# Two layers of gated cross-attention with a ternary feed-forward and a routed one: weight sums, ternary form, query centring and instruction orders moved between engines

**Profiler page.** One profiled execution on the slowest core, in us unless ns is written; L12 is line 12 of the kernel. 1 busy time (PEld: TensorE's weight loads), 2 busy tenths in 40 slices (PEclk: granted clock), 3 DMA queues, 4 the chain that ended last, 5 costly groups with the idle time before them and its releaser, 6 DMA issues.

```text
span 76.6 us, 1563 instructions; the slowest of 8 cores (75.1 to 76.6 us)
## 1 busy us (share of the span) xinstructions
PE 65.0 (85%) x528; PEld 40.5 (53%) x529; DVE 60.0 (78%) x189; ACT 45.8 (60%) x110; POOL 31.9 (42%) x47
## 2 busy tenths in 40 slices
PE   4999996999786998799999985949876999999910
PEld 1436764885555772235888664538642444444600
DVE  1080829979999869997995899996886988999980
ACT  3202016999799999898999986998321066101000
POOL 0020020000039339957358989998002209990000
PEclk9999999999999999999999999999999999999996
DMA  0948962999769980000000000000000000000012
GB/s 9 281 121 291 291 189 86 359 359 366 213 149 287 351 372 21 13 0 0 0 0 0 0 9 0 0 0 0 0 0 0 0 0 0 13 0 0 0 58 79
DMA packets 2779, 7.50 MB, mean 98 GB/s; under 512 B 707, under 2 KB 1491, under 8 KB 2132
## 3 DMA queue, kind: packets, MB, share of 16 engines
q1 hardware_dynamic: 2628, 7.32, 30.2%
q10 hardware_dynamic: 144, 0.09, 0.4%
HBM read 7.15 MB, written 0.26 MB: 97 GB/s over the span
## 4 chain that ended last, share of the span: by engine, by line
PE 49%; DVE 32%; issue 7%; ACT 6%; POOL 1%; DVEq 0%
PE bank L606 14%; DVE e_acc L1209 5%; DVE a0t_probsT L1016 5%; DVE a0t_probs L1008 4%; DVE a1t_row_max L1003 4%; PE bank L466 4%; PE bank L584 3%; PE bank L393 3%; PE bank L424 3%; PE bank L481 3%; PE bank L526 3%; PE bank L369 2%; PE bank L452 2%; PE bank L411 2%; PE bank L439 2%
## 5 line engine op out<-in xcount | busy, mean ns | idle before, releaser
L606 PE MATMUL bank<-warm 128*64 128x512 bf16 x35 | 11.8, 472 | 1.1 <-DVE minus_half L1220 1.1
L1387 POOL TENSOR_SCALAR w_r<-w,w_inv 128x512 f32<-128x512 f32 x8 | 5.5, 692 | 14.1 <-DVE w_deq L1045 11.6
L1373 POOL TENSOR_TENSOR ew_low<-ew,ew_high 128x512 f16<-128x512 f32 x8 | 9.2, 1156 | 0.3
L1016 DVE SCALAR_TENSOR_TENSOR a0t_probsT<-bank,a0t_probsT 128x512 f16<-128x512 f32 (+1 forms) x12 | 6.6, 594 | 1.0 <-ACT a0t_probsT L700 0.9
L466 PE MATMUL bank<-v_blocks,a0t_probsT 128*128 128x51 f16 x120 | 5.4, 186 | 2.0 <-DVE a0t_probsT L1016 1.4
L606 PEld LDWEIGHTS bank<-warm 128*64 128x64 bf16 x35 | 4.1, 130 | 5.7 <-issue 3.0
L452 PE MATMUL bank<-first,a0t_probs 128*128 128x128 f32 x40 | 5.8, 278 | 1.3 <-ACT a0t_probs L735 1.1
L1209 DVE SCALAR_TENSOR_TENSOR e_acc<-bank,e_mix_w,e_acc 128x256 f32<-128x256 f32 x14 | 6.1, 475 | 0.4
L1367 POOL TENSOR_SCALAR ew<-ew 128x512 f32<-128x512 f32 x8 | 5.0, 621 | 3.3 <-ACT ew_high L700 2.7
L466 PEld LDWEIGHTS bank<-v_blocks,a0t_probsT 128*128 128x128 f16 x120 | 4.1, 96 | 3.5 <-DVE a0t_probsT L1016 2.4
L700 ACT ACTIVATE a0t_probsT<-bank 128x512 f16<-128x512 f32 (+1 forms) x12 | 5.6, 520 | 0.2
(11 more groups left out here) (197 smaller groups left out, 161.4 us busy)
## 6 DMA issues: line engine op xcount, KB each, us to landing
w<-w SPq DMA_DIRECT2D x2, 1024.0 KB, 11.2
ew<-experts SPq DMA_DIRECT2D x2, 1024.0 KB, 16.2
layer_sb<-layer SPq DMA_DIRECT2D x1, 1024.0 KB, 16.6
first<-pack_a SPq DMA_DIRECT2D x1, 333.0 KB, 4.2
x_in<-x SPq DMA_DIRECT2D x2, 128.0 KB, 4.2
wq_sb<-wq SPq DMA_DIRECT2D x1, 256.0 KB, 5.3
wv_sb<-wv SPq DMA_DIRECT2D x1, 256.0 KB, 5.9
wo_sb<-wo SPq DMA_DIRECT2D x1, 256.0 KB, 9.9
```

What stands on the lines that cost most here:

```text
L606: pe.matmul(bank[0:64, :], warm[:, :], warm[:, :].unsqueeze(1).to_broadcast([P, HALF // 64, 64]), start=True, stop=True)
L1016: V.scalar_tensor_tensor(a.probsT[:, 1, 4 * b:4 * b + n, :].rearrange("p c s -> p (c s)"), a.bank(b)[:, 0:n * P], PSCALE, a.probsT[:, 0, 4 ...
L1373: G.tensor_tensor(ew_low[:, c, 2 * g:2 * g + 2, :].rearrange("p e n -> p (e n)"), ew[:, c, 2 * g:2 * g + 2, :].rearrange("p e n -> p (e n) ...
L1387: G.tensor_scalar(piece(w12_r, n, i), piece(w12, n, i), w_inv[:, n:n + 1], MAGIC, ALU.mult, ALU.add).then_inc(s_round[n], 1)
```

**Old kernel.**

| | before |
|---|---|
| median of 3 runs | 78.85 us (78.71 to 80.14) |
| the profiled execution's own time | 78.67 us |
| its span on the slowest core (core 4) | 76.6 us (cores 75.1 to 76.6) |
| busy in the span: PE, DVE, ACT, POOL | 65.0, 60.0, 45.8, 31.9 us |
| keep_warm matmuls within PE's busy time | 11.8 us |
| chain that ended last: PE, DVE, issue, ACT, POOL | 49%, 32%, 7%, 6%, 1% |
| granted clock | 1.00 in every stage, 0.69 in the last 2.1 us |

**Task.**

```python
def reference(x, ctx, g_xattn, g_ffn, ...):            # x 8 x 256 x 256, ctx 8 x 77 x 256
    x = x + tanh(g_xattn[0]) * attention0(layernorm(x), ctx)   # 16 heads of 16, 77 keys
    x = x + tanh(g_ffn[0]) * bitlinear_ffn(layernorm(x))
    x = x + tanh(g_xattn[1]) * attention1(layernorm(x), ctx)
    x = x + tanh(g_ffn[1]) * top1_experts(layernorm(x))        # 8 experts, 256 x 256 each
    return x

def bitlinear(x, w, b):                                # w1 1024 x 256, w2 256 x 1024, gelu between
    xr = x * rsqrt(mean(x * x) + 1e-5)
    s = 127 / max(abs(xr)); xq = clip(round(xr * s), -128, 127) / s
    m = mean(abs(w));       wq = clip(round(w / m), -1, 1) * m
    return xq @ wq.T + b
```

**Change tried.**

- `weight_sum` of the first weight goes to another PSUM bank and earlier; that of the second comes in the end of A0.
- The second weight is clipped, rounded and brought to its ternary form by three GpSimd passes of four pieces each (before: one GpSimd pass and one of ScalarE).
- `centre_query` moves from between FF's two turns on PE to the end of A0.
- The mix of the experts is formed with two-tensor operations; the copy to `seen` in every layer norm is gone.
- The two tiles of A0, and of A1, are interleaved more closely, the number of keep_warm matmuls falls from 35 to 31, and the orders of all four programs change.

```diff
+        mix_scale = sb("mix_scale", [P, 2, E])
         centre = sb("centre", [P, 2, P])
         wq1_c = sb("wq1_c", [P, C, D])
         minus_magic = sb("minus_magic", [P, 1])
-        seen = sb("seen", [P, 1])
...
+        s_round2 = sem("w2_clipped_and_rounded")
...
+                    if a.layer == 0 and a.t == 0:
+                        pe.wait_ge(s_mean[0], 1)
...
                 pe.wait_ge(s_abs[n], PIECES)
                 if n == 0:
+                    pe.wait_ge(A0[0].s_shifted, C)
+                else:
                     pe.wait_ge(A0[0].s_probsT_low, 3)
-                else:
-                    pe.wait_ge(s_mean[0], 1)
...
+                if f.t == 1:
+                    pe.wait_ge(s_wq1, 1)
...
+            scores(A0[1])
             probs_turn(A0[0])
-            scores(A0[1])
+            weight_sum(0, banks[0][1][:, 0:PIECES])
+            probs_turn(A0[1])
             weigh(A0[0], 0)
             weigh(A0[0], 1)
             weigh(A0[0], 2)
-            keep_warm(6, banks[0][3])
+            weigh(A0[1], 0)
+            keep_warm(1, banks[1][0])
             heads_turn(A0[0])
-            weight_sum(0, banks[0][0][:, D:D + PIECES])
-            attn_out(A0[0])
-            probs_turn(A0[1])
-            weigh(A0[1], 0)
             weigh(A0[1], 1)
             weigh(A0[1], 2)
+            attn_out(A0[0])
+            heads_turn(A0[1])
+            weight_sum(1, banks[0][0][:, D:D + PIECES])
+            centre_query(banks[1][2])
+            attn_out(A0[1])
+            ff_turn(FF[0])
+            undo_turn(FF[0])
+            keep_warm(2, banks[1][0])
+            hidden(FF[0])
+            values(1, banks[1][3][:, 0:D])
+            ff_turn(FF[1])
+            keep_warm(1, banks[0][1])
+            undo_turn(FF[1])
+            hidden(FF[1])
             pe.wait_ge(A0[0].s_x_out, 1)
             keys(1, [banks[0][3][:, o * KEYS:(o + 1) * KEYS] for o in range(C)])
-            heads_turn(A0[1])
-            keep_warm(3, banks[1][2])
-            weight_sum(1, banks[0][0][:, D:D + PIECES])
-            attn_out(A0[1])
-            ff_turn(FF[0])
-            values(1, banks[1][3][:, 0:D])
-            undo_turn(FF[0])
-            hidden(FF[0])
-            ff_turn(FF[1])
-            undo_turn(FF[1])
-            keep_warm(3, banks[0][1])
-            hidden(FF[1])
             hidden_turn(FF[0])
             pe.wait_ge(s_k1_copy, 1)
-            centre_query(banks[0][3])
+            value_rows(1, 0, banks[0][3])
+            value_rows(1, 1, banks[1][3])
             ff_out(FF[0])
-            pe.wait_ge(s_wq1, 1)
-            value_rows(1, 0, banks[0][3])
             hidden_turn(FF[1])
...
-            keep_warm(1, banks[0][1])
+            keep_warm(4, banks[0][1])
             weigh(A1[0], 0)
+            probs_turn(A1[1])
             weigh(A1[0], 1)
             weigh(A1[0], 2)
-            probs_turn(A1[1])
+            weigh(A1[1], 0)
+            keep_warm(1, banks[0][0])
             heads_turn(A1[0])
-            weigh(A1[1], 0)
             weigh(A1[1], 1)
             weigh(A1[1], 2)
             attn_out(A1[0])
+            keep_warm(1, banks[0][0])
             heads_turn(A1[1])
+            keep_warm(2, banks[0][0])
             attn_out(A1[1])
+            keep_warm(1, banks[0][0])
             expert_turn(EX[0])
-            keep_warm(5, banks[0][1])
             router(EX[0])
             expert_pair(EX[0], 0)
             expert_turn(EX[1])
             expert_pair(EX[0], 1)
...
-            def ternary(n, i):
+            def ternary(i):
 
                 act.wait_ge(s_fixed, 4)
-                act.wait_ge(s_round[n], i + 1)
-                nc.scalar.activation(piece(w12_t, n, i), piece(w12_r, n, i), ACT.Sign,
-                                     bias=minus_magic[:, 0:1]).then_inc(s_tern[n], 1)
+                act.wait_ge(s_round[0], i + 1)
+                nc.scalar.activation(piece(w12_t, 0, i), piece(w12_r, 0, i), ACT.Sign,
+                                     bias=minus_magic[:, 0:1]).then_inc(s_tern[0], 1)
...
+            weight_abs(1, 0)
+            weight_abs(1, 1)
+            heads_turned(A0[0])
             weight_abs(1, 2)
             weight_abs(1, 3)
+            ternary(0)
+            ternary(1)
             heads_turned(A0[1])
-            ternary(0, 0)
-            ternary(0, 1)
-            ternary(0, 2)
-            ternary(0, 3)
+            gelu_table()
+            ternary(2)
+            ternary(3)
             ff_turned(FF[0])
-            value_high(1, banks[1][3][:, 0:D])
             undo_turned(FF[0])
-            ternary(1, 0)
-            key_copy()
-            ternary(1, 1)
+            query_centred(banks[1][2])
+            expert_high(0)
+            ident_half()
             gelu(FF[0], 0)
             gelu(FF[0], 1)
+            square(FF[0], 0)
             ff_turned(FF[1])
             undo_turned(FF[1])
-            square(FF[0], 0)
+            value_high(1, banks[1][3][:, 0:D])
+            router_high()
             square(FF[0], 1)
-            ternary(1, 2)
-            router_high()
             gelu(FF[1], 0)
-            ternary(1, 3)
             gelu(FF[1], 1)
+            square(FF[1], 0)
...
                 dve.wait_ge(s.s_stats, steps + 1)
-                V.tensor_copy(seen[:, :], s.stats[:, 0:1])
                 V.bn_aggr(s.mean_var[:, :], s.stats[:, :]).then_inc(s.s_stats, 1)
...
+                V.memset(mix_scale[:, 0, :], 1.0 / WSCALE).then_inc(s_eb, 1)
+                V.memset(mix_scale[:, 1, :], PSCALE).then_inc(s_eb, 1)
...
-                V.tensor_scalar(e.mix[:, :], e.tie[:, :], e.tmax[:, 0:1], e.weight[:, 1:2], ALU.is_equal,
-                                ALU.mult).then_inc(e.s_route, 1)
+                V.scalar_tensor_tensor(e.mix[:, :], e.tie[:, :], e.tmax[:, 0:1], e.weight[:, 1:2].to_broadcast([P, E]),
+                                       ALU.is_equal, ALU.mult).then_inc(e.s_route, 1)
                 dve.wait_ge(e.s_route, 7)
-                V.tensor_scalar(e.mix_w[:, :], e.mix[:, :], 1.0 / WSCALE, None, ALU.mult).then_inc(e.s_route, 1)
-                V.tensor_scalar(e.mix_parts[:, 0:E], e.mix[:, :], PSCALE, None, ALU.mult).then_inc(e.s_route, 1)
+                dve.wait_ge(s_eb, 2)
+                V.tensor_tensor(e.mix_w[:, :], e.mix[:, :], mix_scale[:, 0, :], ALU.mult).then_inc(e.s_route, 1)
+                V.tensor_tensor(e.mix_parts[:, 0:E], e.mix[:, :], mix_scale[:, 1, :], ALU.mult).then_inc(e.s_route, 1)
...
+            probs_low(A0[1], 2)
+            centres()
+            heads(A0[1])
             attn_out(A0[0])
+            weight_mean(1, banks[0][0][:, D:D + PIECES])
             ff_norm(FF[0], A0[0].x_out)
-            probs_low(A0[1], 0)
-            probs_low(A0[1], 1)
-            probs_low(A0[1], 2)
-            heads(A0[1])
             ff_step(FF[0])
+            ff_round(FF[0])
             ff_undo(FF[0])
-            ff_round(FF[0])
-            weight_mean(1, banks[0][0][:, D:D + PIECES])
             attn_out(A0[1])
             ff_norm(FF[1], A0[1].x_out)
+            hidden(FF[0])
             ff_step(FF[1])
-            hidden(FF[0])
             ff_round(FF[1])
-            V.memset(ones_row[:, :], 1.0).then_inc(s_router_low, 1)
+            hidden_max(FF[0], 0)
             ff_undo(FF[1])
-            hidden_max(FF[0], 0)
             hidden_step(FF[0], 0)
             hidden_max(FF[0], 1)
             hidden_step(FF[0], 1)
+            hidden(FF[1])
             hidden_round(FF[0])
-            hidden(FF[1])
-            router_low()
-            hidden_norm(FF[0])
...
-            def weight_round(n, i):
-
-                pool.wait_ge(s_mean[n], 3)
-                G.tensor_scalar(piece(w12_r, n, i), piece(w12, n, i), w_inv[:, n:n + 1], MAGIC, ALU.mult,
-                                ALU.add).then_inc(s_round[n], 1)
+            def weight_round(i):
+
+                pool.wait_ge(s_mean[0], 3)
+                G.tensor_scalar(piece(w12_r, 0, i), piece(w12, 0, i), w_inv[:, 0:1], MAGIC, ALU.mult,
+                                ALU.add).then_inc(s_round[0], 1)
+
+            def weight_clip(i):
+
+                pool.wait_ge(s_mean[1], 3)
+                G.tensor_scalar(piece(w12_r, 1, i), piece(w12, 1, i), w_inv[:, 1:2], 1.0, ALU.mult,
+                                ALU.min).then_inc(s_round[1], 1)
+
+            def clip_round(i):
+
+                pool.wait_ge(s_round[1], i + 1)
+                G.tensor_scalar(piece(w12_r, 1, i), piece(w12_r, 1, i), -1.0, MAGIC, ALU.max,
+                                ALU.add).then_inc(s_round2, 1)
+
+            def round_ternary(i):
+
+                pool.wait_ge(s_round2, i + 1)
+                G.tensor_scalar(piece(w12_t, 1, i), piece(w12_r, 1, i), -MAGIC, 0.0, ALU.add,
+                                ALU.add).then_inc(s_tern[1], 1)
...
-            weight_round(0, 0)
-            root(FF[0].norm, FF[0].var_eps, FF[0].s_stats, 3, FF[0].s_norm)
-            weight_round(0, 1)
```

(232 more changed lines are left out.)

**Effect.** The kernel now needs 17.9% more time.

The changed kernel takes 94.19 us (median of 4 runs, 92.86 to 95.75) against 78.8 us before: 1.179 times as long, 95% interval 1.173 to 1.185. It is 14 to 15 us slower where 2 us less were forecast.

The account below looks back on a forecast made before the run. No single limit: the wait ending last in each stage, on a chain between PE and DVE, was taken to count. Gains 1.2 + 0.5 + 0.6 + 0.15 = 2.45 us, less 0.4 for collisions, gave 76.8 us, range 75.2 to 79.2.

Parts of the forecast that it names:

- the price of a pass: Feed-forward: twelve GpSimd passes for the second weight at 0.69 us each, 8.3 us instead of 2.8, ending near 37.
- The rival: Feed-forward: passes of 1.1 us or a late mean, second weight about 4 us later, kernel about 80.3 us; slower: chance 0.15.
- the roots and the rounding between the passes: Feed-forward: roots and a rounding of hidden values stand between GpSimd's twelve passes, which start about 27 and end near 37.
- a start met by luck: Feed-forward: without the centring, the second tile's hidden turn on PE starts near 38.2 instead of 39.51, unless GpSimd is late.
- 1.2 were forecast: Feed-forward: the second tile's result, made at 42.33 before, should come about 1.2 us earlier.
- Both tiles were forecast to leave it within half a microsecond of before: First attention: same work interleaved, DVE and ACT nearly full, 1.73 us of centring added; both tiles leave within half a microsecond.
- half a microsecond forecast: Second attention: two copies of 0.15 us leave the chain and closer interleaving gives perhaps 0.2 us, together 0.5 us.
- 0.75 us were forecast as gain: Experts: the last three additions, 1.48 us, shrink by about 0.6 us; one more copy of 0.15 us goes ahead.
- PE ran without a break up to that addition, as forecast: Experts: PE is busy nearly without a break until 73.1, so the shorter mix step, 1.07 us before, only helps the end.
- the 2 us of the sum: Whole kernel: gains of 2.45 us less some 0.4 us for GpSimd's collisions with DVE, 78.85 - 2.05 = 76.8 us.

**Why the prediction was wrong.**

**The main cause.** The twelve new GpSimd passes on the second weight take 1.92 to 1.99 us each, 23.2 us in all, and the feed-forward waits for them. The first product with the second weight starts at 52.35 us in the span instead of 38.39, which is 14.0 of the 14.5 us by which the span grew. With the same twelve passes written as multiply and add, which leaves out the clip at 1 and -1 and changes nothing else, the kernel took 79.0 us, the time of the kernel before on that chip (79.0). With PE kept at full clock through the wait by 49 more constant matmuls it still took 94.05 us, and with only the last of the three passes written as multiply and add 88.78 us.

**The step that failed: the price of a pass.** The prediction took 0.69 us for each of the twelve, from the rounding of the weights in the kernel before. That row is a multiply and an add; the new passes are multiply-min, max-add and add-add. With the size of the tile the same, the pair of operations decides: run one behind the other in one kernel, multiply-add, multiply-multiply and add-multiply took 0.61 to 0.62 us, and add-add, multiply-min, max-add, multiply-max, max-min and multiply-subtract took 1.92 to 1.95 us. The prediction carried a price over from one form to three for which it had no row. The Trainium skill (GPSIMD Engine Reference, 4.1 Engine selection) says of elementwise add, multiply and max on GpSimd that "1-input is roughly line-rate". In this trace that can be held for multiply-add, where each of two engines rounds half of the hidden values, 128 x 512: 0.69 us on GpSimd and 0.48 on VectorE. It cannot be held for the clips of 1.92 to 1.99 us, and the measurement decides.

**The rival was named, and too small and too unlikely.** The sentence on a slower end had the right mechanism: passes that cost more, a second weight past its first use. It gave them 1.1 us and the kernel 80.3 us; it should have been the 1.9 us measured, and 94. The range, which ended at 79.2 us, took in not even the rival as stated. It also took the roots and the rounding between the passes for GpSimd's time alone, not for work on which PE waits: the root of a norm, late behind the clips, held PE for 3.3 us (through a step on VectorE), and the half of the first tile's hidden values that GpSimd rounds for 4.7 us, before the weight itself held it for 1.9.

**The feed-forward apart from that price: a start met by luck.** The kernel with the twelve passes as multiply and add shows the rest of the change. Its second weight was ready at 35.7 us, where the prediction, at 0.69 us a pass, had it near 37. The prediction also held that PE began to turn the second tile's hidden values at 39.51, behind the centring, 1.3 us after they were rounded, and would begin near 38.2 without it. The trace of the kernel before does not bear that out: VectorE rounds its half until 39.14 and GpSimd its half until 39.69, so the centring cost that turn 0.4 us at most.

```profile
38.65 0.49 DVE L1106 TENSOR_SCALAR f_hm<-f_hid,f_hstep_inv 128x512 f32<-128x512 f32 x1
38.71 0.98 POOL L1381 TENSOR_SCALAR f_hm<-f_hid,f_hstep_inv 128x512 f32<-128x512 f32 x1 [1.57 <-DVE f_hstep_inv L1102]
```

```profile
37.39 0.76 DVE L1108 TENSOR_SCALAR f_hm<-f_hid,f_hstep_inv 128x512 f32<-128x512 f32 x1
38.21 1.09 PE L531 MATMUL bank<-first,f_hm 128*128 128x128 f32 x8
```

With the fast passes (second pair of lines) the turn did begin at 38.21, but because the values themselves were rounded earlier. From the second tile's result of the first attention to its result of the feed-forward, all eight cores took 13.3 us instead of 13.9: a gain of 0.6 us where 1.2 were forecast. (The times 41.36 and 42.33 on the two slowest cores differ by 0.97, but 0.4 of that lies ahead of the stage.) At its end VectorE waited until 41.36 for GpSimd's addition of the bias (f_x_bias), which the new order puts later, while PE's product had ended at 40.70; no run changed that alone.

**The first attention.** Both tiles were forecast to leave it within half a microsecond of before. With the fast passes that held for the second tile (28.1 us against 27.7, medians of the cores), not for the first (24.5 against 20.7).

**The second attention: half a microsecond forecast, none gained.** In the same run this stage took 17.4 us on the slowest core instead of 16.15: a loss of 1.2 us. The kernel before, then the run with fast passes on its slowest core, then on core 2 of the same execution, from 46 to 51 us (busy PE, weight loads, DVE, ACT, POOL with counts, then the granted clock, DMA share, GB/s):

```profile
46.00:51.00 5.00, 3.07 (x46) 2.15 (x47) 5.00 (x8) 4.30 (x9) 5.00 (x6) 1.00 0.00 0
```

```profile
46.00:51.00 5.00, 4.08 (x24) 2.80 (x25) 4.80 (x12) 4.18 (x7) 4.61 (x6) 0.66 0.00 0
```

```profile
46.00:51.00 5.00, 3.53 (x32) 2.44 (x33) 5.00 (x14) 4.39 (x7) 4.66 (x6) 1.00 0.00 0
```

The granted clock averaged 0.66 on three of the cores, between its levels of 2.4 and 1.2 GHz, and stayed at 1.00 on the five others. The program is the same on all, so the cores tell the two causes apart: the stage took 17.4 to 17.5 us on the three and 16.5 on the five. The clock cost 0.9 us and the new order 0.35, instead of giving 0.5. On the slowest core the transposes ahead of which PE idled took 2.36 us (1.55 in the kernel before):

```profile
46.92 2.36 PE L453 MATMUL bank<-first,a0t_probs 128*128 128x128 f32 x10 [1.42 <-ACT a0t_probs L742]
49.22 1.58 PE L611 MATMUL bank<-warm 128*64 128x512 bf16 x4
```

The four constant matmuls behind them stand in place of one. All eight cores idled for those 1.42 us, so that the idling alone does not say why the clock fell on three of them. Most of the 0.35 us lies between the feed-forward's last result and the first maximum of the scores (2.3 us instead of 2.0). The kernel before, then the run with fast passes, from the chain of waits:

```profile
43.34 0.10 DVE a1t_mean_var L950
```

```profile
41.84 0.37 DVE rw_parts L1153
42.21 0.07 DVE rb_parts L1156
...
42.65 0.19 DVE a1t_mean_var L952
```

The copies of 0.15 us are gone, but the step behind each takes 0.19 us instead of 0.10, so that each gives 0.06. And a job for the router, 0.44 us on VectorE, now stands ahead of the statistics.

**The experts: more than forecast.** From the second attention's last result to the start of the last addition that run took 14.6 us instead of 15.6, where 0.75 us were forecast as gain. PE ran without a break up to that addition, as forecast. Together the stages behind the first attention gained 1.2 us where the clock stayed and 0.3 where it fell, not the 2 us of the sum.

**What stays open.** With the second weight's form put back as it was, within the new orders, the kernel took 82.27 us, not 79. Its trace shows GpSimd waiting for small loads until 27.36 us and PE for a key copy until 41.75. The two cores on which the loads came that late ended 1.6 us or more after the others, but neither wait was changed alone.

**What to carry to other kernels.**

A price read from a trace belongs to its form, and on GpSimd the pair of operations is part of the form: before moving work there, find a row with the same two operations, or measure one pass. Where a pass has to stand there, try to write it as multiply and add: add-add as multiply by one and add took 0.61 us instead of 1.92, with the same result. And count what queues behind a long job in the same engine's program: behind the slow passes a norm's root came at 35.82 us in the span, against 29.52 with passes of multiply and add, and a rounding of hidden values at 47.83 against 33.73. A gain read from two profiles is safer from result to result of a stage, on every core, than from two times in two spans.

**What the runs showed of the hardware.**

GpSimd's tensor-scalar pass over 128 x 512 float32 values had two prices, about 0.62 and 1.93 us with two constants, set by the pair of operations; multiply-subtract was in the dear class although multiply-add was in the cheap one. The granted clock fell to 0.50 while PE waited for GpSimd (40 to 50 us). Brought back to 1.00, it left the kernel's time as it was (94.05 against 94.19 us), though the work behind the last pass, up to the second tile's feed-forward result, took 4.2 us instead of 4.8 to 5.8. In the second attention a granted clock of 0.66 instead of 1.00 (46 to 51 us) went with a stage 0.9 us longer, on three cores against five that ran the same program in the same execution.
